# The last attention of a vision transformer tower: each head's scores from a 32-row strip of the array and a PSUM bank of its own, no masked key copies, and maximum and exp over eight heads at once

## The chip, the cores and the metric

The kernel runs on one core of one Trainium2 chip. The time is device microseconds of one launch. Before the change the median of three runs is 3084.1 us (3081.94 to 3085.0).

## The reference

A batch of 64 images of 3 x 176 x 208 is cut into 143 patches of 16 x 16 an image; with two class tokens that makes 145 tokens of width 128. Four layers follow, each with a residual: a test-time-trained linear attention, a sine and cosine table layer, a causal attention with one head, and a block of attention with eight heads and a mixture of eight experts. The change touches the eight-head attention alone (`x` is 64 x 145 x 128, `H` is 8, `HD` is 16):

```
q = (x @ Wq + bq).reshape(b, s, H, HD)
k = (x @ Wk + bk).reshape(b, s, H, HD)
v = (x @ Wv + bv).reshape(b, s, H, HD)
scores = jnp.einsum('bqhd,bkhd->bhqk', q, k) / jnp.sqrt(jnp.float32(HD))
attn = jax.nn.softmax(scores, axis=-1)
o = jnp.einsum('bhqk,bkhd->bqhd', attn, v).reshape(b, s, d) @ Wo + bo
h = _layernorm(x + o, ln1_g, ln1_b)
```

Everything is float32.

## The kernel before

The 64 images go through in 16 chunks of four (`IMGS`), 580 tokens a chunk (`T`). Each engine has one program, and a software pipeline runs over the chunks: `body(i)` does the sine and cosine layer ("trig") of chunk i, the embedding and first layer ("front") of chunk i+1, both attentions ("back") of chunk i-1 and the expert routing of chunk i-2. A body has 32 ticks, one for each half step of trig; in a tick each engine first does what the table in its `back`, `front` and `route` functions gives to that tick, then its trig step. So the order of work on an engine is written out by hand, and engines meet on semaphores: `need(engine, sem, steps, name, chunk)` waits for a named step. Behind the ticks stands `back_end`, in which trig stands still. A tail of expert tiles follows the chunks.

A trig step is: VectorE multiplies 4 x 580 angles (`trig_steps`, L780), wraps them (`trig_wrap`, L788 and L790), ScalarE takes two sines over 2320 elements (L1120), and TensorE multiplies each with 128 x 32 weights into four 32-column strips of the array (L1366, eight products a tick). A float32 product shows as two passes in the trace, so those eight are 16 lines.

The eight heads lie in two groups g of four (`NJ`). Head (g, j) of queries and keys has rows 32j to 32j+15 of group g's 128 rows; row 32j+16+g carries the softmax maximum on the query side and -1 on the key side, so that the second score product comes out with the maximum already taken off.

- **Ticks 16 to 18.** TensorE makes queries, keys and values (L1436, L1443), ScalarE evicts them (L1163, L1168, L1173). In tick 18 GpSimd makes `kM`: for each of the eight heads a copy of the group's keys, times a mask that leaves only that head's 16 rows, plus -1 in its maximum row (L564, eight operations over 580 columns).
- **Ticks 23 to 31, the maximum pass.** There are eight score sets r: four images, two tiles of 73 and 72 queries each (`QS`). TensorE multiplies all 128 rows of the queries with each head's masked keys, four heads into two of the four banks of `bk` and four into the other two (L1457); VectorE reduces each four heads to maxima `m4` (L848, 580 elements each); a tick later TensorE transposes the maxima (L1462), multiplies the next set and then does its trig step. In tick 31 VectorE takes the maxima off the queries (L855).
- **`back_end`, the exp pass.** For each image four steps r: two key tiles t and two groups g. TensorE makes four heads' transposed scores in two banks (`scores`, L1474) while ScalarE takes the exp out of the other two (L1189, 580 elements); so scores and exps alternate between pairs of banks. After the second step of the next image TensorE multiplies the probabilities with the values (`weighted`, L1488, 16 products in four column strips), and ScalarE evicts that into `o4T` (`pv_out`, L1178). Between these stand `fill` pieces: `fill(0)` is trig's projection (L1374), `fill(1)` to `fill(3)` are embeddings of the next images (L1301, products with 96 rows). Before the first exp ScalarE does trig's silu, with a table load for silu and one for exp. Behind the last image come the transposes of the output (L1527), normalisation, and the output projection (L1536).

## Time and profile before

| | |
|---|---|
| three runs | 3081.94, 3084.1, 3085.0 us |
| profiled execution, from first to last instruction | 3076.9 us |
| what the runs' median has around that span | 7.2 us |
| mean granted clock of TensorE in it | 0.870 |
| busy: TensorE, VectorE, ScalarE, GpSimd | 2458.1, 2099.3, 1699.3, 730.2 us |
| score products of the maximum pass and the exp pass | 2048 lines each, 285.0 and 288.4 us of TensorE |
| masked key copies | 128, 157.7 us of GpSimd |

The profiled execution is shown by its span; what lies around it is taken from the timed runs. Busy time of TensorE comes from pipelined products with modelled ends, so it is not TensorE at its peak; the granted clock says at which of its two levels (1.00 is 2.4 GHz, 0.50 is 1.2 GHz) a stretch ran. In the timeline a line begins with its start and its length in us; names without number or version stand for all buffers of a kind (`trig_buf`, `attn_room`, `qk_room` are rooms that several tensors share: `kM` lies in `attn_room`, queries and keys in `qk_room`, the probabilities in `trig_buf`).

### The profile page before, as it was taken

Reading aid. Unit: us, or ns where it says so; the run is one execution under the profiler, and the core shown is the slowest. Engines: PE = TensorE matmul, PEld = TensorE weight load, DVE = VectorE, ACT = ScalarE, POOL = GpSimd, SP = SyncE. Lnnn points to the kernel's source line nnn. Section 1 sums busy time; section 2 is a strip of 40 time slices with the busy share of each in tenths; the row PEclk is TensorE's granted clock in tenths of the full one; section 3 lists DMA queues with packets and bytes.
Section 4 is the critical chain, followed back from the end, with each engine's and each line's share of the span. In section 5 each row is a group of like instructions: output and inputs, shape, how many; then the busy total and the mean of one; then the engine's idle time right before and its main releaser. Section 6 shows DMA issues by size and latency. Waiting matters only on the chain.

```text
span 3076.9 us, 57288 instructions
## 1 busy us (share of the span) xinstructions
PE 2458.1 (80%) x20869; PEld 1782.4 (58%) x20869; DVE 2099.3 (68%) x4876; ACT 1699.3 (55%) x1648; POOL 730.2 (24%) x633
## 2 busy tenths in 40 slices
PE   3678889897988888887979888979898868564776
PEld 3435656565655656564747575756566646463665
DVE  2488787777868585958686868778686866323444
ACT  0276566666656565656574756566566666121232
POOL 0012131312222121313141403132222212204333
PEclk9688989898988888888889898889898889686988
DMA  7412130303030303030302121120301000005554
GB/s 96 50 16 32 16 40 13 43 13 44 13 44 11 39 8 47 9 47 9 48 9 36 21 30 27 17 39 13 44 13 21 1 9 1 9 1 141 166 159 122
DMA packets 159189, 116.35 MB, mean 38 GB/s; under 512 B 39703, under 2 KB 149207, under 8 KB 158928
## 3 DMA queue, kind: packets, MB, share of 16 engines
q1 hardware_dynamic: 143760, 95.97, 19.8%
q0 software_dynamic: 15104, 16.57, 1.9%
q8 instruction: 180, 2.95, 0.4%
q14 instruction: 81, 0.66, 0.1%
q10 hardware_dynamic: 64, 0.20, 0.0%
HBM read 95.64 MB, written 17.74 MB: 37 GB/s over the span
## 4 chain that ended last, share of the span: by engine, by line
PE 53%; DVE 18%; issue 9%; ACT 6%; POOL 5%; DMA 5%; SPq 3%; DVEq 0%; POOLq 0%; ACTq 0%
PE psum L1366 10%; PE psum L1474 9%; PE psum L1457 9%; PE psum L1301 6%; DVE kbuf L780 5%; ACT trig_buf L1120 4%; POOL rstd L516 3%; DMA trig_buf<-expert_rows 3%; PE psum L1321 2%; PE psum L1488 2%; PE psum L1587 2%; DVE kbuf L788 2%; PE psum L1286 2%; DVE bn L708 2%; DMA patches<-in_x_dram 1%
## 5 line engine op out<-in xcount | busy, mean ns | idle before, releaser
L1120 ACT ACTIVATE trig_buf<-kbuf 128x2320 f32<-128x2320 int16 x512 | 1071.2, 2135 | 187.6 <-DVE kbuf L790 171.6
L1366 PE MATMUL psum<-trig_buf,trig_w 128*32 128x290 f32 x8192 | 698.4, 468 | 163.8 <-ACT trig_buf L1120 114.4
L780 DVE TENSOR_SCALAR kbuf<-x2T,lut_s,lut_b 128x580 int16<-128x580 f32 x1024 | 587.1, 635 | 49.4 <-issue 42.5
L1366 PEld LDWEIGHTS psum<-trig_buf,trig_w 128*32 128x32 f32 x8192 | 237.7, 120 | 470.6 <-ACT trig_buf L1120 191.7
L790 DVE TENSOR_SCALAR kbuf<-kbuf 128x4640 int16<-128x4640 int16 x256 | 360.9, 1410 | 9.2 <-DVE kbuf L788 0.4
L1301 PE MATMUL psum<-patches,patch_w 96*128 96x143 f32 x1024 | 262.9, 424 | 49.9 <-DMA patches<-in_x_dram 40.1
L1474 PE MATMUL psum<-qk_room,attn_room 128*73 128x145 f32 (+1 forms) x2048 | 288.4, 300 | 12.5 <-DVE qk_room L855 7.6
L513 POOL TENSOR_SCALAR ve<-mv 116x5 f32<-116x5 f32 x80 | 29.4, 368 | 1101.2 <-DVE mv L713 1101.2
L1457 PE MATMUL psum<-attn_room,qk_room 128*73 128x145 f32 (+1 forms) x2048 | 285.0, 294 | 3.0 <-POOL attn_room L564 1.8
L1474 PEld LDWEIGHTS psum<-qk_room,attn_room 128*73 128x73 f32 (+1 forms) x2048 | 266.4, 150 | 34.4 <-DVE qk_room L855 15.8
L1301 PEld LDWEIGHTS psum<-patches,patch_w 96*128 96x128 f32 x1024 | 223.7, 249 | 82.8 <-DMA patches<-in_x_dram 43.9
L1457 PEld LDWEIGHTS psum<-attn_room,qk_room 128*73 128x73 f32 (+1 forms) x2048 | 261.8, 150 | 15.9 <-issue 14.5
L1189 ACT ACTIVATE trig_buf<-psum 73x580 f32<-73x580 f32 (+1 forms) x256 | 164.6, 649 | 157.3 <-PE psum L1474 157.2
L848 DVE TENSOR_REDUCE m<-psum 73x4 f32<-73x580 f32 (+1 forms) x256 | 185.6, 753 | 92.0 <-PE psum L1457 92.0
L788 DVE TENSOR_SCALAR kbuf<-kbuf 128x2320 int16<-128x2320 int16 x256 | 219.9, 859 | 4.1
L1239 ACT ACTIVATE attn_room<-psum,trig_buf 128x256 f32<-128x256 f32 x176 | 78.2, 473 | 217.6 <-PE psum L1596 217.3
L573 POOL DMA_INDIRECT expert_rows<-rows,row_index x80 | 141.9, 1774 | 228.7 <-issue 149.9
L541 POOL TENSOR_TENSOR h_tok<-h_hold,h_tok 116x640 f32<-116x640 f32 x16 | 27.0, 1688 | 618.4 <-ACT h_tok L1128 618.4
L564 POOL TENSOR_SCALAR attn_room<-qk_room,head_mask,head_neg 128x580 f32<-128x580 f32 x128 | 157.7, 1245 | 47.2 <-ACT qk_room L1168 47.2
L1082 ACT ACTIVATE xT<-psum 128x464 f32<-128x464 f32 x32 | 17.9, 559 | 257.0 <-PE psum L1286 257.0
L516 POOL TENSOR_TENSOR rstd<-ve,minus_half 116x5 f32<-116x5 f32 x80 | 134.6, 1682 | 6.7
L619 POOL DMA_INDIRECT out_dram<-attn_room,tail_ids x88 | 86.5, 983 | 184.5 <-DVE attn_room L1047 170.7
(286 smaller groups left out, 3359.2 us busy)
## 6 DMA issues: line engine op xcount, KB each, us to landing
patches<-in_x_dram SPq DMA_DIRECT2D x192, 143.0 KB, 4.4
patches<-in_x_dram SPq DMA_DIRECT2D x192, 142.3 KB, 6.0
trig_buf<-in_L_ffn_W_dram SPq DMA_DIRECT2D x88, 256.0 KB, 3.3
trig_buf<-expert_rows SPq DMA_DIRECT2D x44, 258.0 KB, 3.8
trig_buf<-in_L_ffn_b_dram SPq DMA_DIRECT2D x44, 64.0 KB, 3.4
out_dram<-attn_room,tail_ids POOLq DMA_INDIRECT x88, 4.0
expert_rows<-rows,row_index POOLq DMA_INDIRECT x80, 4.5
trig_buf<-b_cols SPq DMA_DIRECT2D x44, 2.0 KB, 3.2
```

The costliest lines, as they stand in the source:

```text
L516: nc.gpsimd.tensor_tensor(rstd[name][:, :], ve[name][:, :], minus_half[:, :], ALU.pow).then_inc(sem_out, 1)
L564: i = nc.gpsimd.tensor_scalar(kM[:, NJ * g + j], k4T[:, g], head_mask[:, j:j + 1], head_neg[:, g, j:j + 1], ALU.mult, ALU.add)
L780: i = v.tensor_scalar(kbuf[:, b, 1, j], x2T[:, :], lut_s[:, n:n + 1], lut_b[:, n:n + 1], ALU.mult, ALU.add)
L788: v.tensor_scalar(kbuf[:, b, 0], kbuf[:, b, 1], float(LUT // 4), None, ALU.add).then_inc(t_dve, 1)
L790: v.tensor_scalar(kbuf[:, b], kbuf[:, b], LUT - 1, None, ALU.bitwise_and).then_inc(t_dve, 1)
L848: v.tensor_reduce(m4[0:n, r % 2, :].rearrange("p (j g) -> p j g", j=NJ)[:, :, HD + g], bk[0:n, 2 * g:2 * g + 2, 0:2 * N].rearrange("p a (j ...
L1120: a.activation(trig_buf[:, g % 2, cs], kbuf[:, g % KB, cs], ACT.Sin, bias=MINUS_PI, scale=FROM_LUT).then_inc(t_act, 1)
L1189: a.activation(p4[i % 2][0:n, t, g].rearrange("p (a j) k -> p a (j k)", a=2), bk[0:n, 2 * g:2 * g + 2, 0:2 * N], ACT.Exp, scale=float(HD) ...
L1301: i = mm(fr[:, m // 2, NPATCH * (m % 2):NPATCH * (m % 2) + NPATCH], patch_w[:, k], patches[:, m % 2, :, 2 * k:IW - 1:PS], start=(k == 0), ...
L1366: i = mm(acc_ps[32 * j:32 * j + 32, half, 0:HALF], trig_w[:, at:at + 32], trig_buf[:, g % 2, cs, j, HALF * half:HALF * half + HALF], start ...
L1457: i = mm(bk[0:n, 2 * g + j // 2, N * (j % 2):N * (j % 2) + N], q4T[:, g, at + q0:at + q0 + n], kM[:, NJ * g + j, at:at + N], start=True, s ...
L1474: k = mm(bk[0:n, 2 * g + j // 2, N * (j % 2):N * (j % 2) + N], kM[:, NJ * g + j, at + k0:at + k0 + n], q4T[:, g, at:at + N], start=True, s ...
```

## The change

Scores no longer use masked keys. Each head's product takes the 32 rows of the head from queries and keys (`rows_j`), so TensorE works in four strips of 32 rows, and head j of both groups writes to bank j of `bk`. The -1 of the maximum row now comes with the key bias (`bk_row`). One score set is all eight heads, in all four banks: the maximum pass has one step `s4_r` for the two `s4a_r` and `s4b_r`, the exp pass has two steps an image for four, and VectorE's maximum and ScalarE's exp span 1160 elements for 580. The masks, their setup and GpSimd's copies go. `o4T` moves into the room of the copies, and the probabilities' layout changes to match.

```diff
-           *(f"{s}_{r}" for r in range(2 * IMGS) for s in ("s4a", "s4b", "mT")), *softmax_steps("st"), "o4", "onT", "wo")
+           *(f"{s}_{r}" for r in range(2 * IMGS) for s in ("s4", "mT")), *softmax_steps("st"), "o4", "onT", "wo")
...
-        attn_room = sb("attn_room", [128, H * T])
+        attn_room = sb("attn_room", [128, ATTN])
...
-        kM = attn_flat.rearrange("p (h k) -> p h k", h=H)
+        o4T = attn_flat[:, 0:2 * T].rearrange("p (g k) -> p g k", g=2)
...
-                if tick == 18:
-                    for g in range(2):
-                        need(pool, b_act, BACK_ACT, f"k4{'ab'[g]}", c)
-                        take_waits(pool, pool_waited)
-                        for j in range(NJ):
-                            i = nc.gpsimd.tensor_scalar(kM[:, NJ * g + j], k4T[:, g], head_mask[:, j:j + 1],
-                                                        head_neg[:, g, j:j + 1], ALU.mult, ALU.add)
-                        i.then_inc(b_pool, 1)
...
+            dve.wait_ge(su_dve, 3)
+            for g in range(2):
+                v.memset(bk_row[:, g, :, HD + g:HD + g + 1], -1.0)
...
-                        for g in range(2):
-                            need(dve, b_pe, BACK_PE, f"s4{'ab'[g]}_{r}", c)
-                            v.tensor_reduce(m4[0:n, r % 2, :].rearrange("p (j g) -> p j g", j=NJ)[:, :, HD + g],
-                                            bk[0:n, 2 * g:2 * g + 2, 0:2 * N].rearrange("p a (j k) -> p a j k", j=2), AX,
-                                            ALU.max).then_inc(b_dve, 1)
+                        need(dve, b_pe, BACK_PE, f"s4_{r}", c)
+                        v.tensor_reduce(m4[0:n, r % 2, :].rearrange("p (j e) -> p j e", j=NJ)[:, :, HD:HD + 2],
+                                        bk[0:n, :, 0:2 * N].rearrange("p j (g k) -> p j g k", g=2), AX,
+                                        ALU.max).then_inc(b_dve, 1)
...
-                        a.activation(p4[i % 2][0:n, t, g].rearrange("p (a j) k -> p a (j k)", a=2),
-                                     bk[0:n, 2 * g:2 * g + 2, 0:2 * N], ACT.Exp, scale=float(HD) ** -0.5).then_inc(b_act, 1)
-                        if r == 1 and i:
+                        a.activation(p4[i % 2][0:n, t].rearrange("p j g k -> p j (g k)"), bk[0:n, :, 0:2 * N], ACT.Exp,
+                                     scale=float(HD) ** -0.5).then_inc(b_act, 1)
+                        if t == 0 and i:
                             pv_out(i - 1, c)
...
                         for g in range(2):
-                            if r:
-                                need(pe, b_dve, BACK_DVE, f"s4{'ab'[g]}_{r - 1}", c)
-                            else:
-                                need(pe, b_act, BACK_ACT, "v4b", c)
-                                need(pe, b_pool, BACK_POOL, f"kM{'ab'[g]}", c)
                             for j in range(NJ):
-                                i = mm(bk[0:n, 2 * g + j // 2, N * (j % 2):N * (j % 2) + N], q4T[:, g, at + q0:at + q0 + n],
-                                       kM[:, NJ * g + j, at:at + N], start=True, stop=True)
-                            i.then_inc(b_pe, 1)
+                                rows_j = slice(32 * j, 32 * j + 32)
+                                i = mm(bk[0:n, j, N * g:N * g + N], q4T[rows_j, g, at + q0:at + q0 + n],
+                                       k4T[rows_j, g, at:at + N], start=True, stop=True)
+                        i.then_inc(b_pe, 1)
...
-                for j in range(NJ):
-                    k = mm(bk[0:n, 2 * g + j // 2, N * (j % 2):N * (j % 2) + N], kM[:, NJ * g + j, at + k0:at + k0 + n],
-                           q4T[:, g, at:at + N], start=True, stop=True)
+                for g in range(2):
+                    for j in range(NJ):
+                        rows_j = slice(32 * j, 32 * j + 32)
+                        k = mm(bk[0:n, j, N * g:N * g + N], k4T[rows_j, g, at + k0:at + k0 + n],
+                               q4T[rows_j, g, at:at + N], start=True, stop=True)
...
                 for i in range(IMGS):
-                    for r in range(4):
-                        scores(r, i, c)
-                        if i == 0 and r < 2:
-                            fill(r)
-                        if r == 1 and i:
-                            weighted(i - 1, c, trig_c)
+                    scores(0, i, c)
+                    if i:
+                        weighted(i - 1, c, trig_c)
+                    else:
+                        fill(0)
+                    scores(1, i, c)
+                    if i == 0:
+                        fill(1)
```

Left out above are the step tables of the other engines, the removal of the masks' setup on GpSimd, and the counts of setup semaphores. The change removes lines, so a line number of the changed kernel is lower than that of the same line before.

TensorE, the start of `back_end` in the second body with a back part, before (L1474 are scores, L1374 the projection, L1301 an embedding, L1488 weighted values):

```order
L1474 MATMUL psum<-qk_room,attn_room 73x145 x4
L1374 MATMUL psum<-proj_w,x_room 116x128 x5
L1474 MATMUL psum<-qk_room,attn_room 73x145 x4
L1301 MATMUL psum<-patches,patch_w 128x143 x8
L1474 MATMUL psum<-qk_room,attn_room 72x145 x8
L1474 MATMUL psum<-qk_room,attn_room 73x145 x8
L1488 MATMUL psum<-trig_buf,v 32x145 x16
```

The same place with the change (L1455, L1354, L1281 and L1469 are the same four):

```order
L1455 MATMUL psum<-qk_room 73x145 x8
L1354 MATMUL psum<-proj_w,x_room 116x128 x5
L1455 MATMUL psum<-qk_room 72x145 x8
L1281 MATMUL psum<-patches,patch_w 128x143 x8
L1455 MATMUL psum<-qk_room 73x145 x8
L1469 MATMUL psum<-trig_buf,v 32x145 x16
L1455 MATMUL psum<-qk_room 72x145 x8
```

The embedding stood in front of the first scores that wait for an exp; now the second score set, which waits for the first exp in the same banks, stands in front of the embedding.

ScalarE, the exp pass of the same body up to the second eviction of weighted values, before (L1189 exp, L1178 eviction):

```order
L1189 ACT_TABLE_LOAD
L1189 ACTIVATE trig_buf<-psum 73x580 x2
L1189 ACTIVATE trig_buf<-psum 72x580 x2
L1189 ACTIVATE trig_buf<-psum 73x580 x2
L1178 ACTIVATE qk_room<-psum 128x2x145
L1189 ACTIVATE trig_buf<-psum 72x580 x2
```

And with the change (L1169 and L1160):

```order
L1169 ACT_TABLE_LOAD
L1169 ACTIVATE trig_buf<-psum 73x1160
L1169 ACTIVATE trig_buf<-psum 72x1160
L1169 ACTIVATE trig_buf<-psum 73x1160
L1160 ACTIVATE attn_room<-psum 128x2x145
L1169 ACTIVATE trig_buf<-psum 72x1160
```

Each pair of exps has become one of twice the length; the eviction keeps its place behind the first key tile of the next image.

## Rows read from the trace of the kernel before

**Rows 1.** The page, the chain of waits that ended last, shares by engine.

```profile
PE 53%; DVE 18%; issue 9%; ACT 6%; POOL 5%; DMA 5%; SPq 3%; DVEq 0%; POOLq 0%; ACTq 0%
```

**Rows 2.** Timeline, 1435 to 1453 us (start, length, engine, line, idle before).

```profile
1435.22 10.19 POOL L564 TENSOR_SCALAR attn_room<-qk_room,head_mask,head_neg 128x580 f32<-128x580 f32 x8 [2.27 <-ACT qk_room L1168]
...
1439.15 6.18 ACT L1120 ACTIVATE trig_buf<-kbuf 128x2320 f32<-128x2320 int16 x3
1439.31 4.10 DVE L780 TENSOR_SCALAR kbuf<-x2T,lut_s,lut_b 128x580 int16<-128x580 f32 x4
...
1446.74 8.33 ACT L1120 ACTIVATE trig_buf<-kbuf 128x2320 f32<-128x2320 int16 x4 [1.41 <-DVE kbuf L790]
...
1450.05 2.19 PE L1457 MATMUL psum<-attn_room,qk_room 128*73 128x145 f32 x16
...
1452.28 0.76 DVE L848 TENSOR_REDUCE m<-psum 73x4 f32<-73x580 f32 x1 [0.23 <-PE psum L1457]
```

**Rows 3.** Timeline, 1459 to 1478 us, maximum pass.

```profile
1459.67 2.04 DVE L780 TENSOR_SCALAR kbuf<-x2T,lut_s,lut_b 128x580 int16<-128x580 f32 x4
...
1465.05 1.42 DVE L848 TENSOR_REDUCE m<-psum 73x4 f32<-73x580 f32 x2
...
1471.96 4.17 ACT L1120 ACTIVATE trig_buf<-kbuf 128x2320 f32<-128x2320 int16 x2 [2.55 <-DVE kbuf L790]
...
1476.77 1.19 PE L1366 MATMUL psum<-trig_buf,trig_w 128*32 128x290 f32 x16
```

**Rows 4.** Timeline of TensorE's products, 1315 to 1345 us, exp pass.

```profile
1315.49 1.25 PE L1374 MATMUL psum<-proj_w,x_room 128*116 128x128 f32 x10
...
1317.57 4.05 PE L1301 MATMUL psum<-patches,patch_w 96*128 96x143 f32 x16
...
1333.36 4.17 PE L1474 MATMUL psum<-qk_room,attn_room 128*72 128x145 f32 x32
...
1341.60 1.20 PE L1488 MATMUL psum<-trig_buf,v 73*32 73x145 f32 x32 [0.81 <-ACT trig_buf L1189]
1343.33 1.31 PE L1527 MATMUL psum<-ident,qk_room 128*116 128x128 f32 x10 [0.53 <-ACT qk_room L1178]
```

**Rows 5.** Timeline of ScalarE, 1314 to 1343 us, exp pass.

```profile
1314.11 0.65 ACT L1125 ACTIVATE x_room<-psum 128x580 f32<-128x580 f32 x1 [1.30 <-PE psum L1366]
...
1320.16 1.19 ACT L1189 ACTIVATE trig_buf<-psum 73x580 f32<-73x580 f32 x2
...
1335.59 0.65 ACT L1189 ACTIVATE trig_buf<-psum 72x580 f32<-72x580 f32 x1 [0.34 <-PE psum L1474]
...
1342.86 0.41 ACT L1178 ACTIVATE qk_room<-psum 128x290 f32<-128x290 f32 x1 [1.39 <-PE psum L1488]
```

**Rows 6.** Lines L1393 and L1395, first attention's scores (ns min/median/max, first and last start).

```profile
L1393 PE MATMUL psum<-attn_room x8: 225/226/283, 1372.1 to 1372.6; 64*73 64x73 f32 x8
...
L1395 PE MATMUL psum<-attn_room x8: 281/283/342, 1372.1 to 1373.0; 64*72 64x145 f32 x8
```

**Rows 7.** Groups by line, 1300 to 1480 us (busy us, mean ns, idle before).

```profile
L804 DVE TENSOR_REDUCE m<-s 73x8 f32<-73x1160 f32 x1 | 1.4, 1357 | 0.0
```

**Rows 8.** Stretches: length, busy PE, PEld, DVE, ACT, POOL (count), granted clock, DMA.

```profile
1317.50:1321.10 3.60, 3.60 (x17) 3.08 (x16) 1.57 (x4) 3.56 (x5) 1.54 (x1) 1.00 0.00 0
1321.10:1324.50 3.40, 3.40 (x16) 3.33 (x15) 3.22 (x13) 0.90 (x2) 1.97 (x3) 0.50 0.51 92
1324.50:1348.40 23.90, 22.55 (x256) 20.02 (x255) 11.84 (x16) 10.10 (x17) 0.41 (x1) 1.00 0.23 25
...
1358.70:1368.90 10.20, 9.54 (x54) 6.22 (x55) 6.65 (x19) 2.20 (x3) 2.76 (x2) 0.50 0.62 85
1427.00:1450.00 23.00, 16.33 (x173) 8.49 (x165) 21.51 (x37) 18.48 (x14) 12.99 (x10) 1.00 0.00 1
```

**Rows 9.** Timeline, a tick's trig products in the stretch from 1358.70.

```profile
1359.36 2.16 PE L1366 MATMUL psum<-trig_buf,trig_w 128*32 128x290 f32 x16 [4.92 <-issue]
```

**Rows 10.** The chain of waits in order of time, the first image's load.

```profile
42.41 6.50 DMA patches<-in_x_dram
```

More of the change, by code:

```diff
@@ L70 @@
 NOWHERE = 16384
+ATTN = 5 * T + 2 * IMGS * D
 MINUS_PI = -3.1415925
@@ L92, in softmax_steps @@
     for i in range(IMGS):
-        steps += [f"{name}0_{i}", f"{name}1_{i}"] + ([f"pv_{i - 1}"] if i else []) + [f"{name}2_{i}", f"{name}3_{i}"]
+        steps += [f"{name}0_{i}"] + ([f"pv_{i - 1}"] if i else []) + [f"{name}1_{i}"]
     return (*steps, f"pv_{IMGS - 1}")
 BACK_PE = ("x3T", "q3", "k3", "s3", "v3a", "v3b", "pTa", "oT", "o3", "x4T", "q4", "k4", "v4",
-           *(f"{s}_{r}" for r in range(2 * IMGS) for s in ("s4a", "s4b", "mT")), *softmax_steps("st"), "o4", "onT", "wo")
+           *(f"{s}_{r}" for r in range(2 * IMGS) for s in ("s4", "mT")), *softmax_steps("st"), "o4", "onT", "wo")
 BACK_ACT = ("x3Ta", "x3Tb", "q3", "k3", "v3a", "v3b", "e3", "pTa", "pTb", "oT", "x4Ta", "x4Tb",
@@ L102 @@
             "bny", "lny", "zy", "h3", "bn4", "ln4", "x4",
-            *(f"s4{h}_{r}" for r in range(2 * IMGS) for h in "ab"), "qm0", "qm1", "rsum", "on")
-BACK_POOL = ("epsy", "rstdy", "eps4", "rstd4", "x4b", "kMa", "kMb")
+            *(f"s4_{r}" for r in range(2 * IMGS)), "qm0", "qm1", "rsum", "on")
+BACK_POOL = ("epsy", "rstdy", "eps4", "rstd4", "x4b")
 ROUTE_PE = ("tT", "gate", "rank")
@@ L216, in vit_tower @@
         k4T = qk_room[:, 2 * T:4 * T].rearrange("p (g k) -> p g k", g=2)
-        o4T = k4T
         s3 = sb("s3", [QA, 2, IMGS, N])
         e3 = attn_flat[0:QA, 0:2 * IMGS * N].rearrange("p (a i k) -> p a i k", a=2, i=IMGS)
-        p4 = [trig[0:QA, b].rearrange("p j k -> p (j k)").rearrange("p (t g j k) -> p t g j k", t=2, g=2, j=NJ)
+        p4 = [trig[0:QA, b].rearrange("p j k -> p (j k)").rearrange("p (t j g k) -> p t j g k", t=2, g=2, j=NJ)
               for b in range(2)]
@@ L1469, in scores @@
                 if i or t:
-                    need(pe, b_act, BACK_ACT, f"exp{r - 2}_{i}" if t else f"exp{r + 2}_{i - 1}", c)
+                    need(pe, b_act, BACK_ACT, f"exp0_{i}" if t else f"exp1_{i - 1}", c)
                 else:
                     need(pe, b_dve, BACK_DVE, "qm1", c)
-                for j in range(NJ):
-                    k = mm(bk[0:n, 2 * g + j // 2, N * (j % 2):N * (j % 2) + N], kM[:, NJ * g + j, at + k0:at + k0 + n],
-                           q4T[:, g, at:at + N], start=True, stop=True)
+                for g in range(2):
[3 more added lines that the diff above has]
+                               q4T[rows_j, g, at:at + N], start=True, stop=True)
                 k.then_inc(b_pe, 1)
             def weighted(i, c, trig_c):
-                need(pe, b_act, BACK_ACT, f"exp3_{i}", c)
+                need(pe, b_act, BACK_ACT, f"exp1_{i}", c)
                 if i >= 2:
@@ L1488, in weighted @@
                             last = mm(acc_ps[32 * j:32 * j + 32, i % 2, N * g:N * g + N], v4[0:n, t, i, NJ * g + j],
-                                      p4[i % 2][0:n, t, g, j], start=(t == 0), stop=(t == 1))
+                                      p4[i % 2][0:n, t, j, g], start=(t == 0), stop=(t == 1))
                 last.then_inc(b_pe, 1)
@@ L1516, in back_end @@
                 for i in range(IMGS):
-                    for r in range(4):
-                        scores(r, i, c)
-                        if i == 0 and r < 2:
-                            fill(r)
-                        if r == 1 and i:
-                            weighted(i - 1, c, trig_c)
+                    scores(0, i, c)
+                    if i:
+                        weighted(i - 1, c, trig_c)
+                    else:
+                        fill(0)
+                    scores(1, i, c)
+                    if i == 0:
+                        fill(1)
                 weighted(IMGS - 1, c, trig_c)
@@ L1623 @@
 SU_DVE = 46
-POOL_SETUP = 21 + 3 * E
+POOL_SETUP = 15 + 3 * E
 _INS = ['x', 'cls_tok', 'L0_tok_W', 'L0_tok_b', 'L0_tok_cls_token', 'L0_tok_pos_emb', 'L0_attn_W_phi', 'L0_attn_b_phi',
```

29 lines of the change are left out of this document (9 added, 20 removed).

## The prediction

> **What bounds the kernel now.** I read the chain of waits first. TensorE carries 53% of the span and VectorE 18% [rows 1], so the time is a relay between engines and not one full engine. I then followed one chunk of four images through the timeline; sixteen chunks run, about 164 us apart. Three stretches hold the last attention.
>
> In the first, GpSimd makes the masked key copies for 10.19 us from 1435.22 [rows 2]. In that time VectorE's four angle products take 4.10 us, where a later set takes 2.04 [rows 2, 3]. ScalarE's three sines run from 1439.15 to 1445.33, and the next one starts at 1446.74: ScalarE stood 1.41 us, and its line names VectorE. TensorE's first score set comes behind that sine's products, at 1450.05.
>
> In the second, the maximum pass, VectorE is the bound. Each score set ends in two maxima (1.42 us together), between them come angle work and wrapping, and ScalarE waits 2.55 us before each pair of sines for VectorE [rows 3]. TensorE's 2.19 us for a set lies beside VectorE's work, except at the pass's two ends.
>
> In the third, the exp pass, TensorE is the bound: four scores-and-exp steps of an image take it 4.17 us and the weighted values 1.20 [rows 4], while ScalarE idles 0.34 us between exps of 0.65 [rows 5]. Before it, silu and two table loads keep ScalarE until 1320.16, and TensorE uses that hole for an embedding of 4.05 us [rows 4, 5].
>
> **Prices.** A score set of eight heads becomes four row strips with four passes each. The nearest row is the first attention, whose two 64-row strips run side by side: eight passes of 145 columns start from 1372.1 to 1373.0, and the eight of the other strip from 1372.1 to 1372.6 [rows 6]. That is 0.13 us a pass in a strip, with the other strip's passes costing it nothing. Four passes and the last one's 0.28 make **0.7 us** with TensorE's clock at full level. If strips do not overlap the price stays 2.19 [rows 2]. One maximum over 1160 elements is 1.36, by a reduction of that size from SBUF [rows 7]. One exp over 1160 is 1.12: 0.41 for 290 elements and 0.65 for 580 [rows 5] make 0.24 per 290. A hand-over between ScalarE and TensorE is 0.1; the row shows 0.06 (1342.80 to 1342.86) [rows 4, 5].
>
> **TensorE's clock.** This decides the sign. During the embedding of 1317.5 to 1321.1 TensorE is recorded as busy without a gap (3.60 of 3.60), and behind it the granted clock is 0.50, the lower of its two levels (1.2 and 2.4 GHz). It rises behind a stretch of 128-row score products back to back, and stays at 1.00 through the exp pass, which is full of them [rows 8]. So a record full of 96-row products does not hold the clock, and dense 128-row products restore it. The change takes exactly these away: its score products use 32 rows of the array each, four at a time for 0.7 us, and then wait for an exp. It also leaves TensorE idle from the end of the projection until the first exp ends, and puts the embedding behind that. I take the clock to be at 0.50 from there through the whole exp pass. Against this speaks one stretch, 1427 to 1450, where TensorE is busy 16.33 of 23 us and holds 1.00 [rows 8]; its products use all 128 rows. At the lower level a tick's trig products take 2.16 us [rows 8, 9] instead of 1.19 [rows 3], so a score set takes 1.3 and weighted values (1.20 at the full level, as the trig products) 2.16.
>
> **The change, part by part,** for each of the 15 chunks that run beside trig work:
>
> 1. *No masked copies.* The angle products alone win back 4.10 − 2.04 = 2.06 us of VectorE, more than the 1.41 that ScalarE stood. The sine and the first score set come 1.41 us earlier; the rest of VectorE's gain waits for ScalarE.
> 2. *Score set and maximum.* Before, the second maximum ends at 1452.28 + 0.76 = 1453.04 [rows 2]. Now the set starts at 1448.64 (clock still full), ends at 1449.35, and the one maximum at 1450.8: 2.24 earlier, with part 1. Five further maxima (1.36 for 1.42) add 0.3. The last pair of sines is 2.5 earlier. The last trig products started at 1476.77, though their sine was done at 1471.96 + 4.17 = 1476.13 [rows 3]: they sat behind the last maximum's transpose, which is now out of the way (−0.6). The projection started 0.73 after its input's copy ended (1314.11 + 0.65; 1315.49), behind a first score group that now ends in time (−0.6) [rows 4, 5]. **Sum to the projection: −3.7.** If VectorE gains less or the transposes stay late it is −2.5; if the wraps gain too, −4.5.
> 3. *Exp pass,* counted from the projection's start. The first exp starts 4.67 later, as now (1315.49 to 1320.16), and ends at 5.79. The banks are single now: the second score set waits for that exp (0.1 + 1.3, to 7.2), and the embedding, which ran in the hole, is queued behind it: 4.05, to 11.25. The second exp hides there. From then an image costs 0.1 + 1.3 + 2.16 (the weighted values of the image before, longer than the exp beside them) + 1.3 + 0.1 + 1.12 = 6.1, where 4.17 + 1.20 = 5.4 less some overlap stands now. Three images: the last weighted values start at 29.5. Now they start at 1341.60 − 1315.49 = 26.1. **+3.4.**
> 4. *Behind it at the lower level:* these weighted values 2.16 for 1.20, the transposes of the output 2.3 for 1.31 [rows 4], and half of the doubling of the output projection (ten passes like these, level unknown there): **+1.0, +1.0, +0.5.**
>
> Together −3.7 + 3.4 + 2.5 = **+2.2 us a chunk, +33 for 15.** The last chunk has no sines: it saves the wait for the copies and pays in the exp pass; I put it at 0. Moving the output to other memory, the new layout of the probabilities and the two key-bias fills add no wait: the fills lie under the first image load that everything waits for (to 48.9) [rows 10]. The profiled execution has a span of 3076.9; the timed runs' median, 3084.1, has 7.2 around it, which stays. 3084 + 33 is 3117, and I round down to **3114** since the clock may come back somewhat earlier behind the pass. Own range of this case, from the two ends of part 2 (−1, +1) and of the clock's return (−2, +2): 3062 to 3165.
>
> The gaps of 0.34 us between exps [rows 5] exist because the scores alternate between two pairs of banks. The Trainium skill ("Perfetto Trace Analysis", Optimizing Tensor Performance) says that independent product groups should rotate through PSUM banks, so that the eviction of one overlaps the next; the change gives that up. With the rotation an image would cost TensorE's own 1.3 + 2.16 + 1.3 = 4.8 and the sum would be some 55 us lower; I take the serial sum, since each set fills all four banks.
>
> **Rivals.**
> *Faster: the clock stays up.* Place: the exp pass. Products in four strips at once would count for the clock like 128-row products. For it: they fill the array while they last, and the stretch 1427 to 1450. Then an image is 0.1 + 0.7 + 0.1 + 1.12 + 0.1 + 0.7 + 0.1 + 1.12 = 4.0, the last weighted values start at 6.6 + 4.05 + 12.1 = 22.8 (−3.3), and nothing of part 4 is paid: −7.0 a chunk, and up to −12 in the last. That is 2967; with the first image still at the lower level, 2990. I say 2978. It decides for faster as soon as an image falls below about 5.3 us.
> *Clock goes back and forth.* Half of the pass at each level: an image at 5.0, part 3 near 0, part 4 half: −2.5 a chunk, 3045. The Trainium skill ("TensorE: Matmul & The Clock Gate", A second HAM failure mode) describes such swings where TensorE pauses briefly between groups in cycling banks; by that rule it is this case.
> *Strips run in turn* (the change doesn't do what it says). A set stays 2.19, every step is serial: an image 7.0 in the exp pass, +7; in the maximum pass a tick becomes 2.19 + 1.36 + 0.4 = 3.95 instead of 3.36, +2. About +9.4 a chunk, 3225. Against it: the two strips of the first attention [rows 6].
>
> **Chances.** Lower clock 0.62, clock up 0.16, back and forth 0.12, strips in turn 0.07, something else 0.03. Two runs of this kernel can be told apart from about 0.2%, 6 us. In the likeliest case the sum is +33 with ends of −22 and +81, so I give it 0.77 slower, 0.10 the same and 0.13 faster. Faster: 0.16 + 0.11 + 0.08 = 0.35; the same 0.07; slower 0.58. The range needs most of the likeliest case and has to reach into the clock-up case: 2970 to 3165.
>
> **What would show it.** The strips: score lines of 0.7 us at granted clock 1.00 and about 1.3 at 0.50 for 16 passes. Part 1: no ScalarE wait for the wrap behind the old copies, angle products at 2.04 there. Part 2: the sines' waits for VectorE stay near 2.5 and the pass ends 3.7 us earlier. The order: the embedding behind the second score set, with TensorE idle ahead of it. The clock: 0.50 from there to the output transposes, images 6 us apart. If images come 4 us apart at granted clock 1.00, the forecast is wrong at the clock; if score lines are 2 us at 1.00, at the strips.

## The result, and the profile after

The changed kernel takes 3066.1 us (median of 4 runs, 3061.0 to 3071.5) where the kernel before takes 3084.6 (3081.9 to 3087.5): a ratio of 0.9934, 95% interval 0.9914 to 0.9954. It is 18 us faster; the forecast was 30 us slower. The span of the profiled execution went from 3076.9 to 3059.2 us, the mean granted clock of TensorE from 0.87 to 0.80. The time fell while TensorE slowed down, so something gave back more than the clock took.

The page's shares of the chain that ended last answer [rows 1]: TensorE fell from 53% to 40%, VectorE rose from 18% to 21%.

```profile
PE 40%; DVE 21%; issue 13%; ACT 11%; POOL 5%; DMA 5%; SPq 4%; DVEq 0%; ACTq 0%; POOLq 0%
```

**The exp pass** of the chunk of [rows 4, 5], TensorE's and ScalarE's timeline (columns as there; L1354 is the projection, L1455 scores, L1281 an embedding, L1469 weighted values, L1510 the output's transposes, L1169 an exp):

```profile
1300.94 1.35 PE L1354 MATMUL psum<-proj_w,x_room 128*116 128x128 f32 x10
1306.88 1.26 PE L1455 MATMUL psum<-qk_room 32*72 32x145 f32 x16 [4.59 <-ACT trig_buf L1169]
1308.07 4.23 PE L1281 MATMUL psum<-patches,patch_w 96*128 96x143 f32 x16
1312.24 1.25 PE L1455 MATMUL psum<-qk_room 32*73 32x145 f32 x16
...
1318.02 1.26 PE L1455 MATMUL psum<-qk_room 32*73 32x145 f32 x16 [1.25 <-ACT trig_buf L1169]
1319.21 2.16 PE L1469 MATMUL psum<-trig_buf,v 73*32 73x145 f32 x32
1321.30 1.26 PE L1455 MATMUL psum<-qk_room 32*72 32x145 f32 x16
1323.81 1.25 PE L1455 MATMUL psum<-qk_room 32*73 32x145 f32 x16 [1.25 <-ACT trig_buf L1169]
...
1329.67 2.16 PE L1469 MATMUL psum<-trig_buf,v 73*32 73x145 f32 x32 [1.33 <-ACT trig_buf L1169]
1332.36 2.38 PE L1510 MATMUL psum<-ident,attn_room 128*116 128x128 f32 x10 [0.53 <-ACT attn_room L1160]
```

```profile
1308.21 1.14 ACT L1169 ACTIVATE trig_buf<-psum 72x1160 f32<-72x1160 f32 x1 [1.38 <-PE psum L1455]
1313.56 1.14 ACT L1169 ACTIVATE trig_buf<-psum 73x1160 f32<-73x1160 f32 x1 [4.21 <-PE psum L1455]
```

Part 3 of the forecast stands here line by line: TensorE waits 4.59 us for the first exp, the second score set goes ahead of the embedding, ScalarE then waits 4.21 us for the third, and images come 5.79 us apart (1318.02 to 1323.81). Score sets take 1.25, weighted values 2.16. The clock is where it was put, 0.50 from TensorE's wait for the first exp to the transposes (windows of the same chunk; columns as in [rows 8]):

```profile
1292.00:1304.60 12.60, 7.74 (x109) 4.23 (x109) 10.78 (x13) 7.94 (x9) 0.05 (x1) 1.00 0.01 2
1304.60:1335.30 30.70, 24.05 (x270) 18.05 (x271) 14.81 (x30) 11.81 (x13) 3.87 (x4) 0.50 0.22 30
1335.30:1349.00 13.70, 9.47 (x57) 7.92 (x60) 5.30 (x21) 6.16 (x5) 1.45 (x2) 1.00 0.78 98
1349.00:1352.40 3.40, 3.40 (x22) 2.51 (x11) 1.78 (x7) 0.00 (x0) 2.64 (x1) 0.50 1.12 130
1352.40:1369.40 17.00, 15.60 (x153) 10.07 (x151) 12.39 (x28) 14.22 (x14) 0.00 (x0) 1.00 0.43 55
```

**The copies and the maximum pass** (answering [rows 2, 3]; L1102 sines, L1437 a score set, L830 the maximum). Seven sines run without the stop of 1.41 us, a set of eight heads takes 0.73 us at the full level, its maximum 1.36:

```profile
1426.11 14.29 ACT L1102 ACTIVATE trig_buf<-kbuf 128x2320 f32<-128x2320 int16 x7
1435.49 0.73 PE L1437 MATMUL psum<-qk_room 32*73 32x145 f32 x16
1436.29 1.36 DVE L830 TENSOR_REDUCE m<-psum 73x8 f32<-73x1160 f32 x1 [2.46 <-PE psum L1437]
```

**Behind the loop's turn.** Before, the lower level lay from 1358.7 to 1368.9 [rows 8] and the first two sets of trig products took 2.16 us each [rows 9]. Now it is over at 1352.4, and they take 1.62 and 1.19 (L1346):

```profile
1348.34 1.62 PE L1346 MATMUL psum<-trig_buf,trig_w 128*32 128x290 f32 x16 [4.23 <-issue]
1354.56 1.19 PE L1346 MATMUL psum<-trig_buf,trig_w 128*32 128x290 f32 x16
```

**Where a chunk's time went.** One chunk's rows can mislead here, so I cut eleven chunks in a row, the third to the thirteenth, by the starts of nine instructions (sines counted from 0) and took means. Stretch A runs from the last product of the output projection, over the loop's turn, to the first query product of the next chunk; B to sine 10, C to sine 20, D to sine 24 (the copies), E to the last sine (the maximum pass), F to the projection, G to the last weighted values (the exp pass), H to the output's transposes, I to the output projection's last product. The experiments are in the same table.

```
us                   A      B      C     D      E     F      G     H      I    sum
before             13.55  27.31  43.09  9.73  24.63  5.40  25.82  1.73  10.73  162.0
changed            12.20  27.19  42.99  8.12  22.53  4.14  28.73  2.69  11.52  160.1
e1 no copies       12.09  27.27  43.07  8.13  23.89  5.40  24.61  1.73  10.82  157.0
e5 + new maxima    13.15  27.35  43.27  8.12  22.58  4.45  24.61  1.73  10.52  155.8
e2 copies again    13.37  27.30  42.90  9.76  23.22  4.14  28.50  2.69  11.64  163.5
e3 embed first     12.47  27.32  42.93  8.12  22.54  4.14  25.56  2.69  11.84  157.6
e12 + dense at in  13.98  27.31  42.92  8.12  22.56  4.14  22.61  2.69  11.86  156.2
e4 + four dense    13.59  27.50  42.91  8.12  22.14  4.14  22.34  1.73  10.41  152.9
e9 + two dense     15.45  27.20  42.91  8.12  22.58  4.14  20.02  1.73  11.10  153.3
e11 + one dense    12.21  27.22  42.89  8.13  22.60  4.14  20.13  1.73  11.14  150.2
e8 four, old order 18.43  27.09  42.95  8.13  22.60  4.14  27.10  1.73  10.78  162.9
e10 two, old order 14.91  27.46  43.01  8.12  22.20  4.14  25.01  1.73  10.42  157.0
```

The changed kernel loses 4.7 us a chunk in G, H and I, where 5.9 were forecast. It gains 5.0 in D, E and F, where 3.7 were forecast, and 1.6 in A, B and C, where nothing was. Of the 17.7 us of the span, 22.2 are gained up to the output projection of the last chunk but one and 0.5 in the last chunk; the expert work behind it takes 5.0 longer (323.9 to 328.9). I did not take that stretch apart; in the runs below it lies anywhere between 318.5 and 342.1 us.

### The profile page after: what moved, and what is told of

Read it like the earlier page. It is cut to its first block, busy times and chain, and to the rows that moved or that the text cites. A ratio compares the mean times of both kernels' runs of the same rounds, so it can differ in the third digit from the quotient of the medians.

```text
span 3059.2 us, 56400 instructions
## 1 busy us (share of the span) xinstructions
PE 2235.1 (73%) x20869; PEld 1478.9 (48%) x20869; DVE 2028.9 (66%) x4750; ACT 1675.9 (55%) x1520; POOL 573.6 (19%) x499
## 3 DMA queue, kind: packets, MB, share of 16 engines
q1 hardware_dynamic: 143760, 95.97, 20.1%
## 4 chain that ended last, share of the span: by engine, by line
PE 40%; DVE 21%; issue 13%; ACT 11%; POOL 5%; DMA 5%; SPq 4%; DVEq 0%; ACTq 0%; POOLq 0%
PE psum L1346 7%; ACT trig_buf L1102 6%; PE psum L1281 6%; DVE kbuf L763 5%; PE psum L1455 5%; PE psum L1469 4%; DVE m L830 3%; POOL rstd L504 3%; DMA trig_buf<-expert_rows 3%; ACT trig_buf L1169 3%; PE psum L1301 2%; PE psum L1570 2%; DVE kbuf L771 2%; PE psum L1266 2%; DVE bn L691 2%
## 5 line engine op out<-in xcount | busy, mean ns | idle before, releaser
L1102 ACT ACTIVATE trig_buf<-kbuf 128x2320 f32<-128x2320 int16 x512 | 1067.7, 2135 | 140.8 <-PE psum L1346 109.1
L1346 PE MATMUL psum<-trig_buf,trig_w 128*32 128x290 f32 x8192 | 689.0, 464 | 140.3 <-ACT trig_buf L1102 94.0
L763 DVE TENSOR_SCALAR kbuf<-x2T,lut_s,lut_b 128x580 int16<-128x580 f32 x1024 | 553.6, 602 | 51.6 <-issue 44.7
L1346 PEld LDWEIGHTS psum<-trig_buf,trig_w 128*32 128x32 f32 x8192 | 236.1, 119 | 445.7 <-ACT trig_buf L1102 189.8
L773 DVE TENSOR_SCALAR kbuf<-kbuf 128x4640 int16<-128x4640 int16 x256 | 350.7, 1370 | 8.8
L1281 PE MATMUL psum<-patches,patch_w 96*128 96x143 f32 x1024 | 265.0, 426 | 50.5 <-DMA patches<-in_x_dram 39.9
L1281 PEld LDWEIGHTS psum<-patches,patch_w 96*128 96x128 f32 x1024 | 229.9, 264 | 83.8 <-DMA patches<-in_x_dram 45.0
L1169 ACT ACTIVATE trig_buf<-psum 73x1160 f32<-73x1160 f32 (+1 forms) x128 | 145.1, 1134 | 188.4 <-PE psum L1455 188.2
L830 DVE TENSOR_REDUCE m<-psum 73x8 f32<-73x1160 f32 (+1 forms) x128 | 173.7, 1357 | 93.9 <-PE psum L1437 93.9
L1455 PE MATMUL psum<-qk_room 32*73 32x145 f32 (+1 forms) x2048 | 151.9, 439 | 112.5 <-ACT trig_buf L1169 110.0
L771 DVE TENSOR_SCALAR kbuf<-kbuf 128x2320 int16<-128x2320 int16 x256 | 205.4, 802 | 4.1
L1455 PEld LDWEIGHTS psum<-qk_room 32*73 32x73 f32 (+1 forms) x2048 | 98.3, 215 | 164.3 <-ACT trig_buf L1169 128.8
L1469 PE MATMUL psum<-trig_buf,v 73*32 73x145 f32 (+1 forms) x2048 | 138.3, 448 | 20.9 <-ACT trig_buf L1169 20.9
L1442 PE MATMUL psum<-ident,m 73*128 73x73 f32 (+1 forms) x128 | 36.9, 288 | 128.9 <-DVE m L830 128.1
```

What stands on the lines that cost most here:

```text
L763: i = v.tensor_scalar(kbuf[:, b, 1, j], x2T[:, :], lut_s[:, n:n + 1], lut_b[:, n:n + 1], ALU.mult, ALU.add)
L771: v.tensor_scalar(kbuf[:, b, 0], kbuf[:, b, 1], float(LUT // 4), None, ALU.add).then_inc(t_dve, 1)
L773: v.tensor_scalar(kbuf[:, b], kbuf[:, b], LUT - 1, None, ALU.bitwise_and).then_inc(t_dve, 1)
L830: v.tensor_reduce(m4[0:n, r % 2, :].rearrange("p (j e) -> p j e", j=NJ)[:, :, HD:HD + 2], bk[0:n, :, 0:2 * N].rearrange("p j (g k) -> p j ...
L1102: a.activation(trig_buf[:, g % 2, cs], kbuf[:, g % KB, cs], ACT.Sin, bias=MINUS_PI, scale=FROM_LUT).then_inc(t_act, 1)
L1169: a.activation(p4[i % 2][0:n, t].rearrange("p j g k -> p j (g k)"), bk[0:n, :, 0:2 * N], ACT.Exp, scale=float(HD) ** -0.5).then_inc(b_act, 1)
```

## The experiments

Each ratio is to the kernel before, run on the same chip, with its 95% interval.

**e1: the copies alone.** In the kernel before:

```diff
-                if tick == 18:
-                    for g in range(2):
...
-                            i = nc.gpsimd.tensor_scalar(kM[:, NJ * g + j], k4T[:, g], head_mask[:, j:j + 1],
...
-                                       kM[:, NJ * g + j, at:at + N], start=True, stop=True)
+                                       k4T[:, g, at:at + N], start=True, stop=True)
```

> The kernel before with GpSimd's masked copies left out and nothing else of the change: the score products read all 128 rows of the plain keys (so the scores are sums over four heads, with no maximum taken off), and the output of the attention goes to the memory that the copies had. Theory A: the copies cost 1.4 us a chunk at the sine behind them and nothing else, so 15 x 1.4 = 21 us off the time of the kernel before, 3063 (3055 to 3070); where the lower level of TensorE's clock behind the loop's turn falls is another matter, and may add or take up to 3 us a chunk. Theory B: the copies are behind all of the 4.2 us a chunk that the changed kernel gained between the first and the 23rd sine: 3020 to 3030. Theory C: the gain is lost at a later wait: 3080 to 3085.

Measured: ratio 0.9792 (0.9769 to 0.9815), 3030 us. Without the copies alone the kernel is 63 us faster, more than with the whole change. By the table: D −1.6 (the stop of ScalarE), E −0.7, A −1.5, G −1.2. Sines run as in the changed kernel:

```profile
1409.31 14.29 ACT L1112 ACTIVATE trig_buf<-kbuf 128x2320 f32<-128x2320 int16 x7
```

Only D is work taken away. VectorE's work there is no longer slowed: the four angle products take 2.05 us (L772) for 4.10 [rows 2], and the two wraps behind them 0.76 and 1.37 for 1.27 and 1.88:

```profile
1412.77 2.05 DVE L772 TENSOR_SCALAR kbuf<-x2T,lut_s,lut_b 128x580 int16<-128x580 f32 x4
```

In A and G the same instructions are quicker, at a higher granted clock: over the exp pass it is 1.00 in the mean of the eleven chunks for 0.95 before, and in the first 20 us behind the output projection 0.83 for 0.78. Not all of A is the clock: TensorE's first product behind the loop's turn comes 4.38 us behind the output projection in the mean of ten turns, for 5.06 before. Theory A had the price of the copies, theory B the gain; the clock makes up most of the difference.

**e2: the copies put back**, in the changed kernel, read by nothing but waited for:

```diff
+                if tick == 18:
+                    for g in range(2):
...
+                            i = nc.gpsimd.tensor_scalar(kM[:, NJ * g + j], k4T[:, g], head_mask[:, j:j + 1],
...
+                            need(pe, b_pool, BACK_POOL, "kMb", c)
```

> The changed kernel with GpSimd's masked copies made again at their old tick, read by nothing, and with the wait for them ahead of the first score set. Theory A (the copies are worth 1.4 us a chunk): 3066 + 21 = 3087 (3080 to 3092), the sine behind the copies 1.4 us late, the stretch from the loop's turn to the tenth sine as in the changed kernel. Theory B (the copies are worth 4.2 us a chunk): 3129. Theory C (worth nothing): 3066.

Measured: 1.0050 (1.0032 to 1.0068), 3110 us, some 36 us above the changed kernel by the ratios: between A and B. VectorE's angle products are back at 4.10 us, and ScalarE's stop is back to the hundredth:

```profile
1446.95 4.10 DVE L784 TENSOR_SCALAR kbuf<-x2T,lut_s,lut_b 128x580 int16<-128x580 f32 x4
1454.39 8.33 ACT L1123 ACTIVATE trig_buf<-kbuf 128x2320 f32<-128x2320 int16 x4 [1.41 <-DVE kbuf L794]
```

D is 1.6 longer, E 0.7, A 1.2. So the copies cost a chunk 1.6 us in either kernel, and about as much again in E and A. This run also shows the change without its first part: it is slower than the kernel before.

**e5: the maximum pass alone**, on top of e1, with the exp pass left as before:

```diff
+                                rows_j = slice(32 * j, 32 * j + 32)
+                                i = mm(bk[0:n, j, N * g:N * g + N], q4T[rows_j, g, at + q0:at + q0 + n],
+                                       k4T[rows_j, g, at:at + N], start=True, stop=True)
...
-                        for g in range(2):
-                            need(dve, b_pe, BACK_PE, f"s4{'ab'[g]}_{r}", c)
+                        need(dve, b_pe, BACK_PE, f"s4_{r}", c)
```

> The kernel without the masked copies, and besides the changed kernel's maximum pass (its own 32-row strips, one maximum over eight heads), while the exp pass stays as in the kernel before, with products over all 128 rows of the plain keys (sums over four heads, no maximum taken off). Theory A (the strips and the single maximum are worth about 1.4 us a chunk up to the last sine and 0.6 behind it, the rest of the gain ahead of the projection came from the copies): 15 x 2.0 = 29 us below the run without copies, ratio to the kernel before 0.970 for that run's 0.979; then everything that the changed kernel loses against this one, some 3 to 4 us a chunk, is the exp pass and what lies behind it. Theory B (part 2 brings nothing by itself): ratio 0.979.

Measured: 0.9739 (0.9709 to 0.9768), 3003 us. E falls by 1.3 against e1 and F by 1.0, as theory A has it; A is 1.1 longer and eats half of that, so the ratio lies between the theories' 0.970 and 0.979. Against this run the changed kernel is 2% longer, some 60 us: its exp pass with what follows costs 6.1 us a chunk (G +4.1, H +1.0, I +1.0), and the other stretches give 1.8 of it back, over half of that in A. The three parts of the change thus stand apart: the copies and the maxima gain, the exp pass loses.

**e3: the order.** The embedding goes back into the hole that ScalarE's table loads leave:

```diff
                     else:
                         fill(0)
+                        fill(1)
                     scores(1, i, c)
-                    if i == 0:
-                        fill(1)
```

> The changed kernel with the embedding moved back ahead of the second score set of the first image, into the hole that ScalarE's table loads leave. Theory A (order): the third score set no longer waits for 4.2 us of embedding behind the first pair of exps; the first wait of 4.2 us of ScalarE in the exp pass falls to 1.4, the pass is 2.85 us shorter in the 13 chunks that embed, the granted clock stays at 0.50 there: 3066 - 37 = 3029 (3020 to 3040). Theory B: the chunk's later stretches give it back, as the fall of the clock behind the loop's turn moves with it: 3045 to 3070. Theory C: with the embedding in its old place the clock stays up through the pass: 2970 to 2990.

Measured: 0.9792 (0.9768 to 0.9815), 3031 us, theory A. The third exp waits 1.38 us for 4.21, G is 3.2 shorter, and the clock stays low (0.50 from 1284.0 to 1302.3 in this chunk):

```profile
1289.12 1.14 ACT L1169 ACTIVATE trig_buf<-psum 73x1160 f32<-73x1160 f32 x1 [1.38 <-PE psum L1455]
```

**e4: the clock.** To e3 come dense products of 128 rows, which nobody reads, into columns of a bank that are free there; TensorE would wait for an exp:

```diff
+            def dense(k):
+                for _ in range(k):
+                    mm(fr[:, 1, 290:512], ident[:, :], trig_w[:, 0:222], start=True, stop=True)
...
                         fill(1)
+                        dense(2)
                     scores(1, i, c)
+                    dense(4)
```

> The kernel with the embedding moved back ahead, and besides four products of 128 x 128 weights with 222 columns, whose result nobody reads, behind each second score set of an image, and two behind the embedding; TensorE is waiting for an exp then. Theory A (the clock is what the exp pass costs, and dense 128-row products hold it): granted clock 1.00 through the pass, images 4.1 us apart for 5.8, weighted values 1.2 us for 2.16, the output's transposes 1.3 for 2.4: about 7 us a chunk below the run without them, 2920 (2900 to 2960). Theory B (the waits bound the pass and not the clock): the added products lengthen each image by 0.3 us and the first by 0.7: 3029 + 20 = 3050. Half the pass at each level: 2980.

Measured: 0.9558 (0.9535 to 0.9582), 2955 us. The work has grown and the time has fallen by 2.4% against e3: G −3.2, H −1.0, I −1.4, with weighted values at 1.20 and the output's transposes at 1.31. The forecast's step on the clock is shown by this pair: what the dense products give back is what the lower level costs the changed exp pass beyond its waits. Whether it matters that they use 128 rows, or only that TensorE is no longer idle there, no run separates. Four dense products take 1.77 us, longer than the exp of 1.13 that they lie beside, so images came 4.34 us apart where 4.1 were expected.

**e9, e11, e12: how many.** The same with two, with one, and with none behind the score sets (the two at the way in stay). Here one, as an edit to e4:

```diff
-                    dense(4)
+                    dense(1)
```

> The kernel with the embedding ahead and with two dense products behind each second score set for four (four measured 1.77 us, longer than the exp of 1.13 that they lie beside; two are 0.9). Theory A (two hold the clock too): images 4.0 us apart for 4.34, four times 0.3 us a chunk, 18 us off: ratio to the kernel before 0.950 for 0.956. Theory B (two are too few, and the clock falls to 0.50 in the pass): images 5.8 us apart, ratio 0.98.

> The kernel with the embedding ahead and one dense product behind each second score set. Theory A (one is enough): images 4.0 us apart, granted clock 1.00, ratio 0.950. Theory B (the clock falls in the pass): images 5.8 us apart, ratio 0.98, as without dense products.

> The kernel with the embedding ahead and the two dense products behind that embedding alone, none behind the score sets. Theory A (each image needs a dense product of its own, since strips of 32 rows and their waits do not hold the clock): granted clock 0.50 from the first images on, images 5.8 us apart, ratio to the kernel before 0.98, as with the embedding ahead alone. Theory B (the strips hold the clock once it is up, and the way into the pass is what lost it): 1.00 through the pass, images 3.9 us apart, ratio 0.946. Falling half-way through the pass: 0.965.

Measured: two 0.9514 (0.9495 to 0.9533), 2941 us; one **0.9464** (0.9444 to 0.9484), 2925 us; none 0.9744 (0.9723 to 0.9764), 3011 us. One is enough. Its images come 3.97 us apart (TensorE, L1497 the dense product, and behind it a window of the same pass):

```profile
1551.75 0.73 PE L1455 MATMUL psum<-qk_room 32*73 32x145 f32 x16 [0.53 <-ACT trig_buf L1169]
1552.41 1.20 PE L1469 MATMUL psum<-trig_buf,v 73*32 73x145 f32 x32
1553.74 0.73 PE L1455 MATMUL psum<-qk_room 32*72 32x145 f32 x16
1554.40 0.64 PE L1497 MATMUL psum<-trig_w,ident 128*128 128x222 f32 x2
1555.72 0.73 PE L1455 MATMUL psum<-qk_room 32*73 32x145 f32 x16 [0.68 <-ACT trig_buf L1169]
```

```profile
1560.00:1566.00 6.00, 4.59 (x103) 3.27 (x96) 2.40 (x3) 3.09 (x4) 0.00 (x0) 1.00 0.01 3
```

With none, the level holds for two images and then falls in the middle of the pass, and stays low to its end (windows of one chunk):

```profile
1590.00:1605.00 15.00, 12.33 (x186) 9.33 (x178) 12.86 (x28) 9.77 (x11) 3.94 (x4) 1.00 0.45 61
1605.00:1616.00 11.00, 8.15 (x120) 5.23 (x112) 6.23 (x8) 4.58 (x7) 0.00 (x0) 0.51 0.01 1
```

So for none it is the last of the three expectations, the fall half-way, with a ratio of 0.974 for the 0.965 put: strips and weighted values with waits between them kept the level for a while only. Over the eleven chunks of the table the mean granted clock from the projection to the output's transposes is 0.56 in the changed kernel, 0.61 in e3, 0.76 in e12, 0.95 in e4 and 0.99 in e9 and e11. The Trainium skill ("TensorE: Matmul & The Clock Gate", A second HAM failure mode) tells of a clock that swings where TensorE pauses between groups; the forecast had weighed a pass at both levels by it at 0.12. In the changed kernel the trace differs (0.50 throughout in the window above), in e12 it falls once and does not come back within the pass.

**e8, e10: the clock in the old order.** The changed kernel with four, then with two dense products behind each second score set:

```diff
                     if i == 0:
                         fill(1)
+                    dense(4)
```

> The changed kernel with the four dense products behind each second score set of an image and the embedding in its old place. Theory A (the clock alone, whatever the order): granted clock back at 1.00 from the second image at the latest, images 4.1 us apart for 5.8, about 6 us a chunk off the changed kernel: ratio to the kernel before 0.966 for 0.993. Theory B (the clock only stays up where the embedding lies in front): clock 0.50 through the pass, images 0.3 us longer, ratio 1.000.

> The changed kernel with two dense products behind each second score set and the embedding in its old place. In the run with four the exp pass and its end were 3.3 us a chunk shorter than in the changed kernel, but TensorE's first product behind the loop's turn came 10.4 us after its last one for 4.2, beside an instruction load, and the gain was gone. Theory A (that wait hangs on where the loop's code lies and not on the clock or the order): with another length of the loop it is back at 4 to 5 us, and the ratio to the kernel before is 0.97. Theory B (the wait belongs to this order): 10 us again, ratio 0.99.

Measured: four 0.9931 (0.9908 to 0.9954), two 0.9695 (0.9674 to 0.9716). In both the clock is back in the second image, as theory A has it for e8, and G, H and I together are 3.3 and 5.8 us shorter than in the changed kernel. With four all of it was lost again at the turn, A 18.4 for 12.2: TensorE's first product came 10.35 us behind its last, with no wait shown (answers the 4.92 of [rows 9]):

```profile
1683.98 2.16 PE L1346 MATMUL psum<-trig_buf,trig_w 128*32 128x290 f32 x16 [10.35 <-issue]
```

The page counts the loads of instructions, first of the changed kernel and then of e8 (packets, MB, share):

```profile
q8 instruction: 180, 2.95, 0.5%
```

```profile
q8 instruction: 192, 3.15, 0.5%
```

Twelve loads of 16 KB more. At nearly every turn of either kernel a load starts within 2 us of the output projection's last product and another 7 to 9 us behind it; in the changed kernel TensorE's next product comes between the two, in e8 only behind the second. With a loop of another length (e10) the first product comes 4.4 to 5.1 us behind the output projection, for 9.5 to 12.3 in e8, as theory A has it. It is not the number of products: e4, which has two more in the loop than e8, makes 182 loads and has its first product at 4.1 to 5.2. The Trainium skill ("Runtime: NRT & Kernel Launch", Instruction fetch mechanics) says that a taken branch to code that is not loaded has to wait for its fetch; the loads in the trace agree.

**e6, e7: the turn.** Eight dense products behind the output projection, in e4 and in the kernel before:

```diff
                 i.then_inc(b_pe, 1)
+                dense(8)
```

> The kernel with dense products in the exp pass, with eight more of them behind the output projection, ahead of the loop's turn. Theory A (the first products of a chunk are slow where the lower level of the clock lies on them, for 10.2 us from 4 us behind the output projection): the lower stretch starts later or lasts 3.4 us, the first query product comes 12.2 us behind the output projection for 13.6, 1.4 us a chunk: 18 us off, ratio to the kernel before 0.950 for 0.956. Theory B (the added products only push back the turn): the chunk is 1.5 us longer, ratio 0.962. Theory C (neither matters): 0.956.

> The kernel before, and only the eight dense products behind the output projection, ahead of the loop's turn. Theory A (as for the last run): the first query product comes 12.2 us behind the output projection for 13.55, ratio to the kernel before 0.993. Theory B: the turn is pushed back 1.5 us, ratio 1.007. Theory C: 1.000.

Measured: 0.9612 (0.9579 to 0.9646) and 1.0033 (1.0013 to 1.0052). The first is theory B; the second lies between B (1.007) and C (1.000), and its stretches say B: A is 1.9 us longer than before (15.40), in e6 2.4 longer than in e4 (15.94). TensorE works 3.17 us longer, and the next chunk's first product still comes 4.90 us behind (4.0 to 5.2 at all turns of both):

```profile
1611.25 3.17 PE L1497 MATMUL psum<-trig_w,ident 128*128 128x222 f32 x16
1619.32 2.16 PE L1346 MATMUL psum<-trig_buf,trig_w 128*32 128x290 f32 x16 [4.90 <-issue]
```

So the turn's wait starts when TensorE is done; products ahead of it did not fill it. These two runs were to test the clock in A and do not, since they move it. What bears on it are the chunks of one kernel among themselves. In the kernel before, at eight of ten turns the lower level lasted 10.2 us, from 2.7 to 4.5 us behind the output projection on, and the first query product came at 13.6 to 15.0; at the one where it lasted 3.4 it came at 12.9, at the one of 6.8 at 11.9. In the changed kernel it lasted 3.4 at eight of ten turns, with the query product at 11.8 to 12.8, 6.8 at one, at 11.7, and 10.2 at one, at 13.6. The same instructions stand there in both. Part of that spread is the turn's own wait: TensorE's first product comes 3.5 to 5.8 us behind the output projection, 5.06 in the mean before and 4.61 with the change. Counted from that first product the two kernels agree: the query product follows after 8.8 to 9.3 us where the lower level lasted 10.2, after 8.2 where it lasted 6.8, and after 7.3 to 7.9 where it lasted 3.4.

## Why the prediction missed

**What bounds, and the prices:** right. A set in four strips took 0.73 us at the full level (forecast 0.7) and 1.25 at the lower (1.3); strips run side by side. The maximum took 1.36 and the exp 1.13 (1.12).

**TensorE's clock in the exp pass:** right for this kernel, and shown by e4 and e11 against e3. The embedding behind TensorE's idle time was not needed for it (the level is as low in e3), and the strips alone lost the level only after two images (e12). The forecast case came true, the rivals of a clock that stays up and of strips in turn did not; the price of 4.0 us an image under the first of them is what e11 runs at (3.97).

**Part 3** was +3.4 and is +2.9 in the mean; the images take 5.79 for 6.1, since a set of products starts some 0.1 before the one ahead of it ends. **Part 4** was +2.5 and is +1.75: the weighted values (+0.96) and transposes (2.38 for 1.31) as put, but the output projection ran at the full level again (from 1335.3 on), so its half of a doubling was wrong. The range of this case does not follow from its own terms either: ±1 and ±2 a chunk around 3117 are 3072 to 3162 for 15 chunks, not 3062 to 3165.

**Part 1 and 2, the sum of −3.7 to the projection,** is the first step that failed: it measured −5.0. The copies cost 1.6 (1.41 put) by D in e1 and e2, the strips and maxima 1.3 in E (1.1 put: 0.83 and 0.3), the end of the pass 1.26 in F (1.2 put). What was missing is 0.7 in E that came with the copies. I had read the stop in one chunk, whose first score set took 2.19 us at the full level [rows 2]. ScalarE waits there for VectorE's first maxima; in that chunk 5.6 us lie between the starts of sines 25 and 26, in the other ten of the table 7.0 to 7.4. In one of those the window ahead of its first maximum shows why: granted clock 0.50 over the trig products and the start of the score set, which then takes 2.98 us:

```profile
1112.90:1123.10 10.20, 7.99 (x59) 3.37 (x56) 8.24 (x10) 8.81 (x5) 2.19 (x3) 0.50 0.00 0
```

In e1 the lower level is over before that set in all of the table's chunks, and the set takes 2.20.

**What the sum left out** is the second: A, B and C, −1.6 us. I took the clock's level outside the exp pass, and the wait at the loop's turn, as given. Neither is a property of that code alone: the same instructions stand there, yet the copies alone (e1, e2) move A by 1.2 to 1.5 us. In the changed kernel, over the ten turns, 0.45 us of the gain in A is a shorter wait at the turn and 1.1 lies behind the first product, where the lower level is shorter.

Against the forecast's +2.2 the differences are −1.3 before the projection, −0.5 in the exp pass, −0.75 behind it and −1.6 behind the turn; together they take +2.2 to −1.9 us a chunk. The largest piece lies in a part of the chunk that the sum did not look at. What stays open is why the lower level lasts 10.2 us at one turn and 3.4 at another, and why the turn's wait varies; the rows show only that they do, and what each costs. No run sets either by itself.

## What to carry to other kernels

A transformation that merges small products into wider instructions should be split into its parts before it is judged: here a gain (the copies, 63 us out of the kernel before, 36 back into the changed one) and a loss (the exp pass, 60 us) were sold together. Where the granted clock falls in a stretch full of short waits, one dense product that nobody reads, put beside a wait, can be worth more than the work saved: 0.64 us an image, and two at the way in, brought e3 from 0.979 to 0.946. Price a chunk from the mean of many and look at the clock's level in each, as one chunk's rows can differ from the rest.

## What the runs showed of the hardware

The first product behind a loop's turn comes 2.5 to 5.5 us after TensorE's last one, beside a load of instructions, in every run but e8, and 3.17 us of products put ahead of the turn came on top for the most part (e6, e7). In e8, with sixteen products more in the loop, it comes 9.1 to 12.1 us after; in e4, with eighteen more, it does not. In e9 a second hole opens inside an embedding, 3.14 us in the middle of sixteen products (1.7 to 3.4 over the ten turns), so that its A is 3.2 us longer than that of e11, which differs from it in a single dense product per image:

```profile
1602.36 2.05 PE L1281 MATMUL psum<-patches,patch_w 96*128 96x143 f32 x7
1607.56 2.35 PE L1281 MATMUL psum<-patches,patch_w 96*128 96x143 f32 x9 [3.14 <-issue]
```

That is why two dense products lost to one although their exp pass is as short (20.0 and 20.1 us): ten such turns are more than the 17 us between the two spans.
